# Causal mask of the row maxima: from a TensorE product into VectorE's maximum instruction

### What does this kernel compute?

```python
xn = layernorm(x)                                  # x: (8, 512, 128), 8 batches b
K, Q, V = split(xn @ W_KQV.T)                      # 16 heads of 8
Q, K = rope(Q), rope(K)
scores = einsum('bhqd,bhkd->bhqk', Q, K) / sqrt(8)
scores = where(triu(ones((512, 512)), k=1), -inf, scores)   # causal
s = (softmax(scores) @ V) @ W_O.T
g = silu(xn + moe(rmsnorm(xn)))                    # 8 experts, 2 chosen for each token
out = x + s * g
```

### What was edited?

The product with the mask is removed from the scores of the maxima. VectorE's `tensor_tensor_reduce` adds the mask to a tile of scores, writes the sum back to PSUM, and accumulates the maximum over the row. Each query tile has its own instruction, so that the unit with two tiles of 256 has two. The mask grows from 2 x 128 to 512 columns (zeros, and the causal block last). The products for the exponentials still use the mask in batches 0, 6 and 7. `ks` is filled with ones in one memset, where zeros were followed by ones in rows 96 to 127, and both pairs of stacks are filled at the start. `xs` has five buffers in place of six.

```diff
-MASKED = -1e30
+MASKED, LEAST = -1e30, -3e38
+BF16_ONES = float(np.array([0x3F803F80], np.uint32).view(np.float32)[0])
...
-XBUF, FBUF, HBUF, WBUF = 6, 3, LAG, LAG + 1
+XBUF, FBUF, HBUF, WBUF = 5, 3, LAG, LAG + 1
...
-        mask2 = sb("mask2", [P, 2, P], BF16)
+        mask = sb("mask", [P, S], BF16)
+        key_mask = mask[:, S - P:S]
...
-            for t in (ks[0], qs[0]):
-                nc.gpsimd.memset(t[:, :, :].bitcast(F32), 0.0).then_inc(stacks_made[0], 1)
-            pool.wait_ge(stacks_made[0], 2)
-            nc.gpsimd.memset(ks[0][MROW:P, :, :], 1.0).then_inc(stacks_made[0], 1)
-            pool.wait_ge(stacks_made[0], STACK_SETS[0])
+            for par in range(2):
+                nc.gpsimd.memset(ks[par][:, :, :].bitcast(F32), BF16_ONES).then_inc(stacks_made[par], 1)
+                nc.gpsimd.memset(qs[par][:, :, :].bitcast(F32), 0.0).then_inc(stacks_made[par], 1)
...
                     elif name == "clear":
-                        for t in (ks[1], qs[1]):
-                            nc.gpsimd.memset(t[:, :, :].bitcast(F32), 0.0).then_inc(stacks_made[1], 1)
                         nc.gpsimd.memset(vs[:, :, :, :], 0.0).then_inc(stacks_made[1], 1)
                         nc.gpsimd.memset(weights[:, :, B2_AT:B1_AT], 0.0).then_inc(stacks_made[1], 1)
                         pool.wait_ge(stacks_made[1], 4)
-                        nc.gpsimd.memset(ks[1][MROW:P, :, :], 1.0).then_inc(stacks_made[1], 1)
-                        pool.wait_ge(stacks_made[1], 5)
                         nc.gpsimd.memset(vs[:, :, :, DH:DH + 1], 1.0).then_inc(stacks_made[1], 1)
...
-                if u == 4:
-                    ins = v.tensor_reduce(rowmax[:, 1, 2 * j:2 * j + 2], src.rearrange("p (h k) -> p h k", h=2), AX.X, ALU.max)
-                elif u % 2 == 0:
-                    ins = v.tensor_reduce(rowmax[:, 3, hd:hd + 1], src, AX.X, ALU.max)
-                else:
-                    v.tensor_reduce(rowmax[:, 2, hd:hd + 1], src[:, 0:384], AX.X, ALU.max)
-                    ins = v.tensor_reduce(rowmax[:, 0, hd:hd + 1], src[:, 384:512], AX.X, ALU.max)
+                todo = ((1, 2 * j, 0), (1, 2 * j + 1, 256)) if u == 4 else ((2, hd, 0), (0, hd, 384)) if u % 2 else ((3, hd, 0),)
+                for qt, h, col in todo:
+                    w = P * (qt + 1)
+                    scores = src[:, col:col + w]
+                    ins = v.tensor_tensor_reduce(out=scores, in0=scores, in1=mask[:, S - w:S], scale=1.0, scalar=LEAST,
+                                                 op0=ALU.add, op1=ALU.max, accum_out=rowmax[:, qt, h:h + 1])
                 ins.then_inc(max_done, 1)
...
-                for n, (h, qt, col) in enumerate(todo):
+                for h, qt, col in todo:
                     w = P * (qt + 1)
-                    nc.tensor.matmul(out[:, col:col + w], qs[par][0:MROW, h, P * qt:P * (qt + 1)],
-                                     ks[par][0:MROW, h, 0:w], start=(n == 0), stop=False, skip_group_check=True)
-
-                if u == 4:
-                    dst, m = out.rearrange("p (h k q) -> p h k q", h=2, k=2)[:, :, 1, :], mask2[:, :, :]
-                elif u % 2:
-                    dst, m = out[:, 256:512].rearrange("p (k q) -> p k q", k=2), mask2[:, :, :]
-                else:
-                    dst, m = out[:, 384:512], mask2[:, 0, :]
-                nc.tensor.matmul(dst, identb[:, :], m, start=False, stop=True, skip_group_check=True).then_inc(s_ready, 1)
+                    ins = nc.tensor.matmul(out[:, col:col + w], qs[par][0:MROW, h, P * qt:P * (qt + 1)],
+                                           ks[par][0:MROW, h, 0:w], start=True, stop=True, skip_group_check=True)
+                ins.then_inc(s_ready, 1)
...
-CONSTS, STACK_SETS = 12, (3, 6)
+CONSTS, STACK_SETS = 12, (2, 5)
```

More of the change, by code:

```diff
@@ L485, in _ @@
             nc.gpsimd.memset(zero, 0.0).then_inc(zeroed, 1)
-            made(nc.gpsimd.memset(mask2[:, :, :], 0.0))
+            made(nc.gpsimd.memset(mask[:, :], 0.0))
             made(nc.gpsimd.memset(ltri[:, :], 1.0))
@@ L492, in _ @@
             pool.wait_ge(consts_made, b)
-            made(nc.gpsimd.affine_select(out=mask2[:, :, :], in_=mask2[:, :, :], compare_op=ALU.is_ge, fill=MASKED,
-                                         base=0, pattern=[[0, 2], [-1, P]], channel_multiplier=1))
+            made(nc.gpsimd.affine_select(out=key_mask, in_=key_mask, compare_op=ALU.is_ge, fill=MASKED,
+                                         base=0, pattern=[[-1, P]], channel_multiplier=1))
             made(nc.gpsimd.affine_select(out=ltri[:, :], in_=ltri[:, :], compare_op=ALU.is_gt, fill=0.0,
@@ L967, in score_keys_by_queries @@
                     eye = identb[:, :].unsqueeze(1).to_broadcast([P, len(todo), P])
-                    ins = nc.tensor.matmul(dst, mask2[:, 0, :], eye, start=False, stop=True, skip_group_check=True)
+                    ins = nc.tensor.matmul(dst, key_mask, eye, start=False, stop=True, skip_group_check=True)
                 ins.then_inc(st_ready, 1)
```

### Where does the old version spend its time?

How to read it: one execution, slowest core, us unless ns; L and a number is a source line. 1 busy time by engine, 2 the same in 40 slices (tenths; PEclk the granted TensorE clock), 3 DMA queues, 4 the chain that set the end, 5 groups by cost and what they waited for, 6 DMA issues and landing times.

```text
span 598.3 us, 11950 instructions
## 1 busy us (share of the span) xinstructions
PE 501.3 (84%) x4010; PEld 327.2 (55%) x4010; DVE 463.3 (77%) x1199; ACT 353.4 (59%) x679; POOL 404.9 (68%) x513
## 2 busy tenths in 40 slices
PE   0490777878599999999999999999999996888965
PEld 0270222533276667767786777767776664444532
DVE  7939897688467979789887889789886985798562
ACT  0245010564475878677785877687876865456761
POOL 9349287777446966588665967597666867777740
PEclk9975755998789999999999999999999999899996
DMA  9957718316231244215331334216321435354651
GB/s 281 338 183 163 210 44 183 116 50 179 71 70 41 87 99 92 69 29 142 73 82 40 104 95 89 58 28 163 77 65 36 121 79 135 101 160 142 187 145 52
DMA packets 71815, 67.02 MB, mean 112 GB/s; under 512 B 9499, under 2 KB 63387, under 8 KB 69659
## 3 DMA queue, kind: packets, MB, share of 16 engines
q1 hardware_dynamic: 67659, 57.87, 36.3%
q0 software_dynamic: 4096, 8.40, 4.9%
HBM read 37.78 MB, written 28.45 MB: 111 GB/s over the span
## 4 chain that ended last, share of the span: by engine, by line
PE 50%; POOL 18%; DVE 10%; issue 9%; DMA 8%; ACT 2%; SPq 2%; ACTq 0%; DVEq 0%; POOLq 0%
POOL sorted_d L554 10%; PE bank L1032 9%; PE bank L987 7%; PE bank L958 6%; PE bank L1104 6%; PE bank L1092 5%; PE bank L1040 4%; PE bank L1061 4%; PE bank L996 3%; DMA xs<-sorted_d 3%; DMA xall<-xn_d 2%; PE bank L1082 2%; PE bank L1097 1%; DVE xall L721 1%; PE bank L1074 1%
## 5 line engine op out<-in xcount | busy, mean ns | idle before, releaser
L604 ACT ACTIVATE probs<-bank 128x512 f32<-128x512 f32 x320 | 188.8, 602 | 102.1 <-PE bank L968 62.6
L987 PE MATMUL bank<-ks,qs 96*128 96x512 bf16 (+3 forms) x512 | 131.9, 320 | 34.4 <-DVE expert L788 11.5
L542 POOL TENSOR_SCALAR lin<-lin,xall 128x128 f32<-128x128 f32 x144 | 90.4, 638 | 86.0 <-DVE lin L866 85.9
L958 PE MATMUL bank<-qs,ks 128*128 128x512 bf16 (+3 forms) x512 | 122.1, 303 | 4.2 <-ACT probs L604 2.9
L798 DVE TENSOR_REDUCE rowmax<-bank 128x1 f32<-128x512 f32 x128 | 87.9, 687 | 33.1 <-PE bank L996 32.6
L987 PEld LDWEIGHTS bank<-ks,qs 96*128 96x128 bf16 x512 | 46.0, 101 | 80.9 <-issue 27.9
L1032 PE MATMUL bank<-probs,vs 128*16 128x512 f32 (+3 forms) x1024 | 85.9, 456 | 0.7 <-ACT probs L604 0.7
L996 PE MATMUL bank<-mask,identb 128*128 128x256 bf16 (+1 forms) x320 | 85.7, 268 | 0.0
L800 DVE TENSOR_REDUCE rowmax<-bank 128x1 f32<-128x384 f32 x128 | 70.7, 552 | 11.7 <-PE bank L996 11.3
L554 POOL DMA_INDIRECT sorted_d<-xall,index x64 | 63.1, 986 | 19.1 <-issue 19.1
L665 ACT COPY xall<-weights 128x840 f32 x72 | 64.2, 891 | 6.7 <-DMA sorted_d<-xall,index 6.0
(11 more groups left out here) (165 smaller groups left out, 893.4 us busy)
## 6 DMA issues: line engine op xcount, KB each, us to landing
parts_d<-parts SPq DMA_DIRECT2D x8, 768.0 KB
ks<-parts_d SPq DMA_DIRECT2D x96, 64.0 KB
sorted_d<-probs SPq DMA_DIRECT2D x4, 1152.0 KB, 8.6
xs<-sorted_d SPq DMA_DIRECT2D x72, 64.0 KB, 2.2
y_d<-slot SPq DMA_DIRECT2D x72, 64.0 KB, 1.5
xall<-in_x SPq DMA_DIRECT2D x16, 256.0 KB, 4.3
xp<-xnT_d SPq DMA_DIRECT2D x14, 256.0 KB, 4.9
qs<-parts_d SPq DMA_DIRECT2D x16, 192.0 KB
```

Source lines behind the costliest of these rows:

```text
L542: nc.gpsimd.tensor_scalar(lin[:, a % HBUF, at], lin[:, a % HBUF, at], chosen[:, a % WBUF, LIN_B + c:LIN_B + c + 1], None, ALU.add).then_in ...
L604: nc.scalar.activation(dst, src, ACT.Exp, scale=float(DH) ** -0.5).then_inc(exp_done, 1)
L958: ins = nc.tensor.matmul(out[:, col:col + w], ks[par][:, h, P * kt:P * (kt + 1)], qs[par][:, h, P * kt:S], start=(n == 0 or not by_pe), st ...
L987: nc.tensor.matmul(out[:, col:col + w], qs[par][0:MROW, h, P * qt:P * (qt + 1)], ks[par][0:MROW, h, 0:w], start=(n == 0), stop=False, skip ...
```

### What were the times without the change?

| | us |
|---|---|
| device time, median of 3 | 598.55 (598.05 to 599.35) |
| profiled execution, its own time | 600.08 |
| its span in the profile | 598.3 |
| TensorE (PE) busy | 501.3 (84%) |
| VectorE (DVE) busy | 463.3 (77%) |
| GpSimd (POOL) busy | 404.9 (68%) |
| ScalarE (ACT) busy | 353.4 (59%) |
| TensorE, mask products of the maxima (L996), 320 | 85.7 |
| VectorE, all maxima (L796, L798, L800, L801), 448 | 43.9 + 87.9 + 70.7 + 36.0 |
| GpSimd, first and last scatter (L554) begin | 72.6 and about 153 |

### What was expected?

From 155 to about 530 us TensorE and VectorE were taken to bound the kernel together, with VectorE becoming the limit: 0.12 us more in each of 48 rounds, +6 us, memsets and buffers nothing, giving 604 us, range 586 to 624.

### Did it help?

The kernel now needs 0.79% less time.

The changed kernel takes 593.25 us (median of 20 runs, 587.12 to 598.92) against 597.54 us (20 runs, 593.82 to 600.4). The ratio is 0.9921, with a 95% interval of 0.9893 to 0.9948: 0.8% faster. The forecast was slower, 604 us. Ratios here leave out runs that fell in a slower state, and are not those of the medians printed beside them.

The account below looks back on a forecast made before the run.

Parts of the forecast that it names:

- VectorE's added work: Per round on VectorE: 0.15 us for split maxima plus 0.55 us for handing over, taking its work from 7.0 to 7.75 us.
- TensorE's saving: Mask products removed from TensorE: three of 256 columns at 0.12 us and two of half the width, 0.48 us a round.
- The second operand: VectorE's elementwise PSUM read with a second operand costs 682 ns at 512 columns, the maximum 686, so adding the mask is free.
- The hand-over: Passing on seven accumulated maxima a round on VectorE: nothing to 147 ns each, taken as 0.08 us each, 0.55 us.
- splitting the pair of 256-column maxima in two: On VectorE one instruction becomes two; at 147 ns an instruction beside 1.05 ns a column, adds 0.15 us a round.
- VectorE as the limit at 92% busy: With 7.75 us of work and waits for scores, VectorE sets the round at 8.4 us, being at most about 92% busy.
- the round 0.12 us longer: The round of five score units grows to 8.4 us; 0.12 us times 48 rounds gives +6 us.
- The removed memsets: GpSimd's memsets before its scatters, claimed to lie off the path that sets the pace: worth nothing.
- The strongest other way: Hand-over hidden, VectorE under TensorE's shorter round: 0.3 us saved in each of 48 rounds, 584 us; faster had 0.36.
- The bounds: Total change with the hand-over at its extremes, 0 to 1.0 us a round: -20 and +22 us.

### Why was the prediction wrong?

The prediction said slower, 604 us; the kernel became 0.8% faster, 593.25 us, inside the range (586 to 624) and on the other side of no change. That the range holds it is luck: it was wide enough for both signs. The step that failed is the price of VectorE's added work: it was put at 0.70 us a round (the five score units of a pair of heads, eight rounds to a batch) and measured 0.33, so VectorE did not become the limit. A second step failed beside it: the new fills of the stacks were put at nothing and gave 2.0 us.

The main cause of the measured outcome: the change takes 3.6 us of TensorE's work out of each batch, but little of it reaches the time, and a fill of a buffer that was counted as nothing gives nearly half of the whole gain. The middle batches became 0.4 us shorter, from 66.3 to 65.9. With the new fills alone (each stack filled in one memset, all of them at the start) the kernel of before took 0.9966 of its time, about 2.0 us of the change's 4.7 (interval 0.4 to 3.7 us). The other 2.7 us are what is left of the exchange: with the product gone and the old maximum the ratio was 0.9869, with the product kept and the new maximum 1.0001. Against the fills alone that is a gain of 5.8 us for the product and a cost of 2.1 us for the maximum; their difference, 3.7 us, agrees with the 2.7 us within the intervals.

Step by step:

- **TensorE's saving, 0.48 us in a round of five units.** About right by the distance between starts: in one middle batch of the kernel before, its forty mask products hold TensorE for 3.63 us, 0.45 a round. By busy time, modelled, it is less: in the kernel before and the changed one, both with their input loads issued early, TensorE was busy for 258.75 and 248.93 us of four middle batches (32 rounds), 0.31 us a round.
- **VectorE's added work, 0.70 us a round.** This term was mis-sized, and on it the sign hung. VectorE's busy time over four middle batches rose from 222.24 to 232.81 us, 0.33 us a round. The second operand was nearly free, as said (703 against 686 ns). The hand-over of an accumulated maximum does exist as an instruction of its own, 143 ns long, close to the 147 ns that the prediction had as its upper bound. But the next instruction starts with it, so most of its length costs nothing: 0.48 us from the start of a 384-column maximum to the start of the next, against 0.47 before. The prediction took 0.08 us for each of the seven hand-overs of a round. If the 0.15 us that it put on splitting the pair of 256-column maxima in two is taken out of the 0.33, 0.18 us is left for all seven, 0.03 each.
- **VectorE as the limit at 92% busy, and the round 0.12 us longer.** Not so. No row stood behind the 92%. VectorE was busy for 88% of the four batches (232.81 of 263.56 us), and the round went from 8.28 to 8.24 us.
- **The removed memsets, put at nothing because they lay off the path.** Wrong. GpSimd's memset of ones in the second stack, 6.92 us long, overlapped a conversion on VectorE that took 3.02 us in place of 0.18, in the routing that the scatters wait for. No semaphore joins the two instructions, only their common end. The Trainium skill, "SBUF — State Buffer", section "Who interferes with whom", says that a cast can use the pair of ports which VectorE shares with GpSimd, and that whoever comes second is blocked for the whole instruction. The trace agrees: 3.02 us, ending as the memset ends. With the new fills the first scatter began at 69.45 us instead of 72.62. How much of the 2.0 us came by this conversion was not separated from the rest of the fills.
- **The strongest other way, 584 us by 0.3 us a round saved.** The direction was right, its premise (most of the hand-over is hidden) too, its size not: 0.05 us a round in the middle batches. Nearly half of the gain on this side came from the fills, which this way had at nothing too.
- **The bounds.** At the hand-over's upper bound VectorE's work is 8.2 us a round, at 92% busy 8.9, and 48 rounds give about +29 us, not +22. The range begins at 586 us, above the 578 us that its own lower bound of -20 gives, and above the 584 us of the strongest other way.

Where TensorE's saving went is shown for two parts. First, TensorE meets the load of an input tile late: nine loads of the stacks stand ahead of that load in the DMA queue, it lands after 7.42 us, and with the product gone, the old maximum and six buffers TensorE waited up to 2.9 us a batch for it, 5.1 us in four batches. In the changed kernel itself these waits were 1.6 us in four batches, and 1.0 in the kernel before. With these loads issued early, more buffers and a fourth slot, the mean batch fell by 1.4 us with the product gone and the old maximum, and by 0.4 in the changed kernel (65.7 with six buffers to 65.3); it is then 65.9 us for the kernel before, 65.3 for the changed one and 64.1 with the product gone and the old maximum.

Second, VectorE's longer maximum takes back the 1.2 us between the last two. For what is left of the 3.6 us even with the old maximum and the early loads, 1.7 to 1.8 a batch, the cause stays open. The path that ended last lay on TensorE for 63.1 of 65.9 us of a batch before, and for 43.2 of 64.0 with early loads and no product, 14.3 of the rest on VectorE, which fits the two engines waiting for each other; but TensorE's listed waits rose by half a microsecond only.

Whether five buffers of the input tile instead of six cost anything stays open too: the changed kernel with six had 0.9855 (0.982 to 0.989) against 0.9921 with five, but with the product gone and the old maximum six and five were equal (0.9867 and 0.9869).

### What carries over to other kernels?

A small instruction that a trace shows at 143 ns cost about 30 here: read the distance between two starts, not the length, before giving an added instruction a price. Here one engine was 97% busy and another 85%, and of the work taken from the first only a fraction reached the time; so ask which transfer, queue or engine is just behind the busiest one. And an instruction far longer than its equals is worth a look at what the other engines end at the same moment, even where no semaphore joins them. Before a fall in busy time is believed, compare the number of records with the number of instructions: 32 missing products made TensorE's saving over four batches look about 2.4 us larger.

### What did the runs show of the hardware that was not expected?

- A conversion of 128x32 elements on VectorE took 3.02 and 3.27 us while a GpSimd memset ran, and 0.18 us in every trace without that memset, and in the same two traces after it; the comparisons, sums and multiplications just ahead of it, 0.42 us each while the same memset ran, were not slowed.
- GpSimd's memset of 32 partitions by 8192 bf16 took 6.92 us, twice the 3.51 us of 128 partitions by 4096 f32, though it wrote a quarter of the bytes: twice the elements of a partition.
- A load of 64 KB issued behind nine loads of the stacks took 7.42 us to land, and 5.38 in the kernel before, against a median of 2.2.
- The read-out of an accumulated maximum, 143 ns long, and VectorE's next instruction start at the same time (both at 301.25 us).
